# Issuing the reload of a ring slot 24 instead of 40 schedule ticks after the store that empties it

## The chip, the cores and the metric

One NeuronCore of one Trainium2 chip runs the kernel; the other cores are unused. The metric is the device time of one launch in microseconds (us). Three runs of the kernel before gave 402.31, 404.3 and 402.23 us, median 402.31 us.

## The reference

The input `x` is float32 of shape (32, 128, 56, 56). Two normalisations follow each other, and their result is added to `x`:

```python
def _gn(v, G=32, eps=1e-05):              # group norm: 4 channels of one sample
    g = v.reshape(B_, G, C_ // G, H_, W_)
    return ((g - mean(g)) / sqrt(var(g) + eps)).reshape(v.shape)

def _zca_forward(x, weight, bias, groups=16):   # whitening over all samples
    xf = transpose(x, (1, 0, 2, 3)).reshape(C, M)       # M = N*H*W
    xg = (xf - mean(xf, axis=1)).reshape(16, 8, M)
    cov = einsum('gim,gjm->gij', xg, xg) / M + 1e-4 * eye(8)
    e, v = eigh(cov)
    proj = einsum('gik,gk,gjk->gij', v, rsqrt(e), v)    # inverse square root
    return (einsum('gij,gjm->gim', proj, xg).reshape(C, M)) * weight + bias

x = x + _zca_forward(_gn(x), weight, bias)
```

Whitening works on 16 groups of 8 channels. A group's 8 x 8 covariance needs every sample of its channels, so the whole group must have been read before its first output can be computed. All input (51 MB) is read once and all output (51 MB) written once.

## The kernel before

**Groups and the ring.** The kernel goes through the 16 channel groups one after the other. A group's data is a slot of the SBUF buffer `ring`, of 128 partitions (16 samples x 8 channels), two halves of samples `s` = 0 and 1 (`TILES`), and 3136 pixels. The ring has 7 slots (`RING`); group g lies in slot g mod 7. Everything is done in place: the kernel overwrites a slot by the normalised values, later by the output, and stores the output from there. So groups 0 to 6 are loaded into empty slots at the start, and group g from 7 on can be loaded into half s of its slot only when half s of group g - 7 has been stored.

**Work on a group.** VectorE (DVE) takes statistics of 7 chunks of each half (`bn_stats`, L338; chunks 0 to 2 of a half need the first half of the pixels, chunk 3 and later the second) and waits for the load with them. After a few small matrix products the data is normalised (POOL L314, ACT L499), split into two fp16 parts (ACT L511, POOL L322), transposed (DVE L395) and multiplied on TensorE (PE) into the Gram matrix `ps_gram`. A polynomial iteration of 19 small products ("hops", `ps_small`) computes the inverse square root; each hop waits until DVE (L424) or ACT (L530) has read the hop before it. Last come 8 parts of the output per group: 2 matmuls each (`ps_apply`), written to the ring by ACT (L520, `finish`), four parts for each half s.

**The schedule.** Each engine's program is written out by the same loop over ticks. `TICKS = 64` ticks are one group; a list such as `STORE_AT = [222, 256]` says at which tick, counted from the group's own origin, the step with that number is put in the engine's program. `due(LIST, t)` gives the pairs (group, step) for tick t. Ticks are not times: they only set the order of instructions in each engine's queue. Waits on semaphores do the rest.

**The SP queue.** SyncE (SP) issues every data DMA, and nothing else issues any. Groups 0 to 6 are issued without a wait (L294 to L296). Then follows the loop over ticks (L297 to L302), in which loads due at a tick stand ahead of stores:

```python
def load(g, s):        # L271: 8 DMAs of 196 KB; first the first half of the pixels
    if g >= RING:
        sp.wait_ge(out_stored[r][s], 16 * PAIRS * (g // RING))   # 4 store DMAs landed
    for q in range(HALVES): ...
        sp.dma_start(...).then_inc(x_landed[r][s][q], 16)        # L278
def store(g, s):       # L281: 4 DMAs of 392 KB
    sp.wait_ge(out_ready, PARTS * g + PARTS // TILES * (s + 1))  # ACT finished this half
    for a in range(PAIRS):
        sp.dma_start(...).then_inc(out_stored[r][s], 16)         # L285
```

The engine executes its queue in order, so an instruction behind a wait is not issued before the wait ends. Two stores are due per 64 ticks, 34 and 30 ticks apart. `LOAD_AT` places the load of (g + 7, s) 40 ticks after the store of (g, s), which is past the next store. Counting store batches n = 2g + s, SP's order before is store 0, store 1, load 0, store 2, load 1, store 3, load 2 and so on, up to load 17; then the stores up to 31 alone. "Load n" stands in this document for the 8 DMAs that refill what store n emptied.

Of the kernel before, what the change touches and what calls it, by code (L numbers as in the profile page):

```python
# [18 lines left out]
TILES = N * CG // P  # L19
# [6 lines left out]
RING = 7  # L26
# [46 lines left out]
TICKS = 64  # L73
# [20 lines left out]
APPLY_AT = [191, 197, 203, 210, 220, 228, 236, 243]  # L94
FINISH_AT = [196, 207, 208, 220, 223, 236, 240, 254]
STORE_AT = [222, 256]
LOAD_AT = [STORE_AT[s] + 40 - RING * TICKS for s in range(TILES)]
FIRST_TICK, LAST_TICK = -64, TICKS * (GROUPS - 1) + 258

COLS = {}  # L100
# [35 lines left out]
def zca_residual(nc: bass.Bass, x: bass.AP, weight: bass.AP, bias: bass.AP, const: bass.AP, out: bass.AP):  # L136
    with ExitStack() as ctx:
# [119 lines left out]
        def due(places, t):  # L257

            items = places.items() if isinstance(places, dict) else enumerate(places)
            return [((t - a) // TICKS, k) for k, a in items  # L260
                    if (t - a) % TICKS == 0 and 0 <= (t - a) // TICKS < GROUPS]
# [8 lines left out]
        def _(sp):  # L270
# [26 lines left out]
            for t in ticks:  # L297
                for g, s in due(LOAD_AT, t):
                    if g >= RING:
# [375 lines left out]
```

## Time and profile before

| | us |
|---|---|
| median of 3 runs | 402.31 |
| the profiled execution's own time | 402.31 |
| its span, first to last instruction | 400.5 |
| PE busy | 339.3 (85%) |
| DVE busy | 314.5 (79%) |
| ACT busy | 313.8 (78%) |
| POOL busy | 287.9 (72%) |
| the DMA queue of SP, share of the 16 DMA engines | 80.3% |

The profile is of one execution, on the slowest core (here the only one). PE is matmuls, PEld their weight loads, SPq the sequencer of SP, which only issues DMAs. A slice view divides the span into 40 slices of 10 us. "L278" is line 278 of the kernel. A DMA's landing is the time from the start of its issue to the last of its semaphore updates.

### The profile page before, as it was taken

What the parts mean: (1) busy time and instruction counts of PE and PEld (TensorE: products, weight loads), DVE (VectorE), ACT (ScalarE), POOL (GpSimd) and SP (SyncE); (2) the same over time, 40 slices, a digit from 0 to 9 for tenths busy, and PEclk for the clock granted to TensorE, in tenths of its full rate; (3) what the DMA queues carried; (4) which work ended last, traced back from release to release, by engine and by line L of the source; (5) the groups of instructions that cost most, each with busy time, mean ns of one, the idle gap of its engine ahead of it and who ended that gap; (6) DMA issues with size and microseconds to landing.
All of it is one profiled execution on the core that took longest, in us unless ns stands there. A gap on an engine that the chain in (4) does not pass through costs nothing.

```text
span 400.5 us, 8571 instructions
## 1 busy us (share of the span) xinstructions
PE 339.3 (85%) x3202; PEld 214.2 (53%) x3202; DVE 314.5 (79%) x869; ACT 313.8 (78%) x449; POOL 287.9 (72%) x148
## 2 busy tenths in 40 slices
PE   0114366999999999999999999999999999998891
PEld 0013345666656566656565666565656666554450
DVE  2679999899999999999999999999999984531100
ACT  1065565689999999999999999898989898954572
POOL 0059979978888888889898888888888888820000
PEclk9999999999999999999999999999999999999997
DMA  7999999923999999999999999988993535354667
GB/s 224 278 305 293 295 285 291 291 50 142 292 318 314 320 306 313 304 298 316 313 300 297 297 309 315 301 281 292 319 321 121 181 118 180 124 200 160 211 204 279
DMA packets 18890, 103.72 MB, mean 259 GB/s; under 512 B 6432, under 2 KB 6432, under 8 KB 14752
## 3 DMA queue, kind: packets, MB, share of 16 engines
q1 hardware_dynamic: 18848, 103.18, 80.3%
q8 instruction: 25, 0.41, 0.4%
q14 instruction: 17, 0.14, 0.1%
HBM read 51.77 MB, written 51.38 MB: 258 GB/s over the span
## 4 chain that ended last, share of the span: by engine, by line
PE 80%; DVE 8%; POOL 4%; SPq 3%; issue 2%; ACT 1%; DMA 1%; DVEq 0%
PE ps_apply L557 48%; PE ps_small L557 15%; PE ps_gram L557 13%; PE ps_stat L557 4%; POOL hl_ring L322 3%; DVE bn L338 3%; DVE t_ring L395 3%; SPq L278 2%; DMA wb<-in_L_conv_bias_dram 1%; DVE spread_in L405 1%; ACT tz L530 1%; POOL ring L314 1%; DVE pp L424 0%; ACT hl_ring L511 0%; ACT ring L520 0%
## 5 line engine op out<-in xcount | busy, mean ns | idle before, releaser
L322 POOL TENSOR_TENSOR hl_ring<-ring,hl_ring 128x1024 f16<-128x1024 f32 (+1 forms) x96 | 230.8, 2415 | 41.2 <-ACT hl_ring L511 41.2
L557 PE MATMUL ps_apply<-ring,a_t 128*128 128x392 f32 x512 | 202.2, 520 | 0.0
L520 ACT ACTIVATE ring<-ps_apply,fin_add,scale 128x784 f32<-128x784 f32 x128 | 127.4, 995 | 16.6 <-PE ps_apply L557 16.5
L338 DVE BATCH_NORM_STATS2 bn<-ring 128x6 f32<-128x448 f32 x224 | 128.9, 602 | 8.8 <-DMA ring<-in_x_dram 8.8
L511 ACT CAST hl_ring<-ring 128x1024 f16<-128x1024 f32 (+1 forms) x96 | 129.1, 1371 | 6.7 <-POOL ring L314 3.6
L395 DVE STREAM_TRANSPOSE t_ring<-hl_ring 128x1024 f32<-128x1024 f32 (+1 forms) x96 | 119.2, 1242 | 2.9 <-POOL hl_ring L322 2.8
L557 PEld LDWEIGHTS ps_apply<-ring,a_t 128*128 128x128 f32 x512 | 87.3, 190 | 43.3 <-ACT ring L520 2.7
L557 PE MATMUL ps_gram<-t_ring 128*128 128x64 f16 x1568 | 68.5, 200 | 10.8 <-DVE t_ring L395 10.8
L314 POOL TENSOR_SCALAR ring<-ring,y_mul,y_add 128x1024 f32<-128x1024 f32 (+1 forms) x48 | 57.9, 1212 | 23.5 <-DVE y_add L382 23.5
L499 ACT ACTIVATE ring<-ring,y_add,y_mul 128x1024 f32<-128x1024 f32 (+1 forms) x48 | 59.9, 1249 | 7.9 <-DVE y_add L382 7.9
L557 PEld LDWEIGHTS ps_gram<-t_ring 128*128 128x128 f16 x1568 | 58.2, 102 | 14.0 <-DVE t_ring L395 11.3
L424 DVE SCALAR_TENSOR_TENSOR pp<-ps_small,cst 16x16 f32<-16x16 f32 x112 | 17.2, 154 | 39.3 <-PE ps_small L557 38.0
L557 PEld LDWEIGHTS ps_small<-wv 16*16 16x16 f32 x224 | 12.0, 90 | 46.6 <-issue 35.2
L530 ACT COPY wv<-ps_small 16x32 f32<-16x32 f32 x112 | 18.2, 163 | 17.5 <-PE ps_small L557 17.3
L557 PE MATMUL ps_small<-pp,wv 16*16 16x16 f32 (+1 forms) x224 | 23.5, 178 | 3.0 <-DVE pp L424 3.0
L557 PE MATMUL ps_small<-wv 16*16 16x16 f32 x224 | 23.7, 179 | 2.3 <-ACT wv L530 2.3
L557 PE MATMUL ps_small<-wv,pp 16*16 16x16 f32 x192 | 18.9, 172 | 0.0
L492 ACT ACTIVATE root<-ps_stat 128x2 f32<-128x2 f32 x16 | 2.4, 150 | 19.4 <-DVE ps_stat L360 19.3
L557 PEld LDWEIGHTS ps_small<-pp,wv 16*16 16x16 f32 (+1 forms) x224 | 11.8, 89 | 9.3 <-DVE pp L424 4.1
L557 PEld LDWEIGHTS ps_stat<-dr,cst 128*128 128x128 f32 x64 | 10.6, 216 | 8.8 <-DVE dr L377 5.2
L557 PE MATMUL ps_small<-wb,cst 8*128 8x32 f32 x2 | 0.6, 407 | 17.0 <-DMA wb<-in_L_conv_bias_dram 17.0
L557 PE MATMUL ps_stat<-dr,cst 128*128 128x1 f32 x64 | 9.6, 253 | 4.8 <-DVE dr L377 4.8
(59 smaller groups left out, 199.7 us busy)
## 6 DMA issues: line engine op xcount, KB each, us to landing
ring<-in_x_dram SPq DMA_DIRECT2D x256, 196.0 KB, 4.3
out_dram<-ring SPq DMA_DIRECT2D x128, 392.0 KB, 4.9
cst<-const_dram SPq DMA_DIRECT2D x1, 380.0 KB
wb<-in_L_conv_weight_dram SPq DMA_DIRECT2D x1, 0.5 KB
wb<-in_L_conv_bias_dram SPq DMA_DIRECT2D x1, 0.5 KB
```

The costliest lines, as they stand in the source:

```text
L278: sp.dma_start(ring[a::PAIRS, r, s, px], x_dram[g, s][:, a::PAIRS, px]).then_inc(x_landed[r][s][q], 16)
L314: nc.gpsimd.tensor_scalar(y, y, y_mul[:, i, s:s + 1], y_add[:, i, s:s + 1], ALU.mult, ALU.add).then_inc(y_pool_ready, 1)
L322: nc.gpsimd.tensor_tensor(hl[:, :, 0], ring[:, g % RING, s, px], hl[:, :, 1], ALU.subtract).then_inc(l_ready, 1)
L338: nc.vector.bn_stats(bn[:, g % 2, s, c, :], ring[:, g % RING, s, c * BN:(c + 1) * BN]).then_inc(bn_done, 1)
L395: nc.vector.transpose(words(t_ring[:, i % T_RING, 0:n]), words(hl_ring[:, i % HL_RING, 0:n])).then_inc(t_ready, 1)
L405: nc.vector.tensor_scalar(spread_in[:, g % 2, s], id8w[:, g], y_mul[:, g % STAT_RING, s:s + 1], None, ALU.mult)
L424: nc.vector.scalar_tensor_tensor(out=pp[:, e], in0=s_m[e], scalar=POLY[it][1], in1=ai[:, CW * it:CW * (it + 1)], op0=ALU.mult, op1=ALU.add ...
L499: nc.scalar.activation(y, y, ACT.Identity, bias=y_add[:, i, s:s + 1], scale=y_mul[:, i, s:s + 1]).then_inc(y_act_ready, 1)
L511: nc.scalar.copy(hl_ring[:, i % HL_RING, 0:width(p), 1], ring[:, g % RING, s, px]).then_inc(h_ready, 1)
L520: nc.scalar.activation(ring[:, g % RING, s, px].rearrange("p (a b) -> p a b", a=2), ps_apply[:, i % 2 * 2:i % 2 * 2 + 2, 0:BANK], ACT.Iden ...
L530: nc.scalar.copy(dst, src).then_inc(solve_read[e], 1)
L557: return nc.tensor.matmul(out_, lhsT, rhs, start=start, stop=stop, skip_group_check=True)
```

## The change

One constant differs. The load of (g + 7, s) is put 24 ticks after the store of (g, s) in SP's queue. That is before the next store, which is due 34 or 30 ticks after it. SP's order becomes store 0, load 0, store 1, load 1, store 2, load 2, and so on up to load 17. The waits, the DMAs and all other engines' programs are unchanged.

```diff
 STORE_AT = [222, 256]
-LOAD_AT = [STORE_AT[s] + 40 - RING * TICKS for s in range(TILES)]
+LOAD_AT = [STORE_AT[s] + 24 - RING * TICKS for s in range(TILES)]
```

## Rows read from the trace of the kernel before

**Rows 1.** The page: engines, slices of the span, and DMA.

```profile
PE 339.3 (85%) x3202; PEld 214.2 (53%) x3202; DVE 314.5 (79%) x869; ACT 313.8 (78%) x449; POOL 287.9 (72%) x148
PE   0114366999999999999999999999999999998891
DMA  7999999923999999999999999988993535354667
```

**Rows 2.** Chain that ended last, merged: start us, us, what.

```profile
297.77 0.99 PE ps_small L557 x14
...
318.43 0.96 PE ps_small L557 x14
```

**Rows 3.** Waits of SP's queue: us in total, times, longest us.

```profile
SPq L285 <- ACT ring L520: 89.6, 20, 12.8
```

**Rows 4.** Timeline of SP (start us, us, instruction): whole, then short windows.

```profile
12.35 48.00 SPq L278 DMA_DIRECT2D ring<-in_x_dram  x74
...
88.05 14.40 SPq L285 DMA_DIRECT2D out_dram<-ring  x8
...
99.27 2.00 SPq L285 DMA_DIRECT2D out_dram<-ring  x3
...
102.50 6.69 SPq L278 DMA_DIRECT2D ring<-in_x_dram  x8
109.24 3.77 SPq L285 DMA_DIRECT2D out_dram<-ring  x4
...
235.26 3.75 SPq L285 DMA_DIRECT2D out_dram<-ring  x4
...
278.53 3.84 SPq L285 DMA_DIRECT2D out_dram<-ring  x4
282.42 5.87 SPq L278 DMA_DIRECT2D ring<-in_x_dram  x8
288.34 108.13 SPq L285 DMA_DIRECT2D out_dram<-ring  x52
...
365.86 3.19 SPq L285 DMA_DIRECT2D out_dram<-ring  x4
...
382.55 8.56 SPq L285 DMA_DIRECT2D out_dram<-ring  x8
```

**Rows 5.** Fourth store DMA of batches 0, 2, 14, 19, 31: start us; then its landing.

```profile
L285 SPq DMA_DIRECT2D out_dram<-ring x1: 1146/1146/1146, 90.2 to 90.2; - x1
DMA to landing us min/median/max: 6.1/6.1/6.1
...
L285 SPq DMA_DIRECT2D out_dram<-ring x1: 1470/1470/1470, 111.5 to 111.5; - x1
DMA to landing us min/median/max: 6.6/6.6/6.6
...
L285 SPq DMA_DIRECT2D out_dram<-ring x1: 932/932/932, 238.1 to 238.1; - x1
DMA to landing us min/median/max: 4.8/4.8/4.8
...
L285 SPq DMA_DIRECT2D out_dram<-ring x1: 1167/1167/1167, 291.0 to 291.0; - x1
DMA to landing us min/median/max: 5.2/5.2/5.2
...
L285 SPq DMA_DIRECT2D out_dram<-ring x1: 1158/1158/1158, 395.3 to 395.3; - x1
DMA to landing us min/median/max: 4.6/4.6/4.6
```

**Rows 6.** Fourth and eighth load DMA of the program, issued from 0.74: start; landing.

```profile
L278 SPq DMA_DIRECT2D ring<-in_x_dram x1: 592/592/592, 2.7 to 2.7; - x1
DMA to landing us min/median/max: 3.2/3.2/3.2
...
L278 SPq DMA_DIRECT2D ring<-in_x_dram x1: 592/592/592, 5.3 to 5.3; - x1
DMA to landing us min/median/max: 3.9/3.9/3.9
```

**Rows 7.** DVE's timeline: first chunk of halves 13 s1, 14 s0, 14 s1, 15 s0, 15 s1.

```profile
273.23 0.58 DVE L338 BATCH_NORM_STATS2 bn<-ring 128x6 f32<-128x448 f32 x1
...
283.34 0.62 DVE L338 BATCH_NORM_STATS2 bn<-ring 128x6 f32<-128x448 f32 x1
...
293.86 0.58 DVE L338 BATCH_NORM_STATS2 bn<-ring 128x6 f32<-128x448 f32 x1
...
304.01 0.62 DVE L338 BATCH_NORM_STATS2 bn<-ring 128x6 f32<-128x448 f32 x1
...
314.52 0.58 DVE L338 BATCH_NORM_STATS2 bn<-ring 128x6 f32<-128x448 f32 x1
315.70 0.16 DVE L424 SCALAR_TENSOR_TENSOR pp<-ps_small,cst 16x16 f32<-16x16 f32 x1 [0.59 <-PE ps_small L557]
```

**Rows 8.** PE's timeline: the product that uses that `pp`; two packages of the warm-up.

```profile
316.17 0.20 PE L557 MATMUL ps_small<-pp,wv 16*8 16x8 f32 x2
...
75.64 2.98 PE L557 MATMUL ps_apply<-ring,a_t 128*128 128x392 f32 x4
...
79.20 1.58 PE L557 MATMUL ps_apply<-ring,a_t 128*128 128x392 f32 x4
```

**Rows 9.** Stretches: PE, PEld, DVE, ACT, POOL busy (count), PE clock, DMA share, GB/s.

```profile
366.00:392.00 26.00, 24.48 (x99) 12.32 (x98) 1.83 (x10) 15.66 (x22) 0.00 (x0) 1.00 0.68 224
392.00:400.50 8.50, 0.21 (x1) 0.00 (x0) 0.00 (x0) 1.00 (x1) 0.00 (x0) 0.73 0.74 261
```

## The prediction, made before the changed kernel was run

> **What bounds the kernel now.** I start with the page. PE is the busiest engine, and from slice 9 to slice 36 its digit is 9 in every slice, while DVE, ACT and POOL have a fifth or more of the span idle [rows 1]. The chain of waits confirms it: from about 75 us it is PE work in a pattern that repeats every group, and the same package of small products starts at 297.77 and at 318.43 [rows 2]. So a group costs 20.66 us, half a group 10.33 us, and PE sets both. A change in SP's queue can touch this only by making data late, or by making the last stores late.
>
> Then I read SP itself. Its waits for finished output are 89.6 us in 20 cases [rows 3]. The timeline shows where they are not: from 102.50 to 288.34 SP issues a load batch and a store batch in turn, almost without a pause [rows 4]. Between batch 2 at 109.24 and batch 19 at 288.34 lie 17 batches, so a turn takes 10.54 us, which is hardly slower than PE's 10.33 us. SP keeps pace, but without reserve. The DMA digit is 9 in most of these slices as well [rows 1]. This is the stretch in which the change acts; behind 288.34 only stores are left.
>
> Finally, how early the data is. The last load is issued from 282.42 to 288.29 [rows 4], and DVE starts on its first chunk at 314.52 [rows 7]. That is a cover of about 26 us, worth 2.5 half groups. The earlier loads have more. The whole question is whether this cover is used up.
>
> **The change, part by part.** Nothing is added or removed; 144 load DMAs, in 18 batches of eight, move ahead of one store batch of four each. The wait in front of load n is for the landing of store n. Before, store n + 1 was issued between the two, and by the time SP came to the load, store n was down: load 0 was issued at 102.50, store 0 landed at 90.2 + 6.1 = 96.3 [rows 4, 5]. Now store n is the instruction right in front of the wait, so SP stands still until the store it has just issued is down. Queued behind this wait are the 8 DMAs of load n and then store n + 1, whose own data is ready meanwhile. DVE waits for the loads; nobody but later loads waits for the stores. SP's turn becomes a sum of three terms in series:
>
> 1. Store batch, start of issue to last landing. The batches that are issued straight behind a load are the ones to look at, as the load's tail is still moving. Batch 2: 111.5 + 6.6 - 109.24 = 8.9 us, the longest; batch 14: 238.1 + 4.8 - 235.26 = 7.6 us, the shortest; the 16 such batches, of which these and batch 19 are shown, average 8.1 us [rows 4, 5]. Batch 19 has a load in front and none behind, as every store will have it after the change: 291.0 + 5.2 - 288.34 = 7.9 us. I take 7.9. The lower bound is a store with empty queues, batch 31: its fourth starts at 395.3, a good 2 us after the first, and lands in 4.6, so I use 7.0 us; the upper one is 8.9.
> 2. The wait's end to the next issue: 0.1 us, an estimate; no wait of this kind is in the trace. Zero is the lower bound, 0.3 the upper.
> 3. Eight load DMAs. On a queue that isn't jammed 74 of them took 48.00 us, 0.65 each, so 5.2 us [rows 4]. The 5.87 to 6.69 us of the load batches before contain the back pressure of the stores in front, which will be gone. Bounds 5.1 and 5.5.
>
> The sum is 13.2 us a turn, with bounds of 12.1 (no effect at all, as shown below) and 14.7 (load 17 would be 37 us late, 438 us). This is longer than the 10.33 us in which PE finishes half a group, so SP falls behind by nearly 3 us each turn. DMA has no part in this: it moves less per us than before.
>
> Now the arrival. Store 0 is issued at 88.05 as before and lands at 96.3, so load 0 starts at 96.4, six us earlier than before. Store 1 was issued at 99.27 before [rows 4], but now SP gets to it only at 101.6, and from there on it never waits for ACT. Load n starts at 96.4 + 13.2 n. Its first half of pixels lands with its fourth DMA: on an empty queue that is 2.7 + 3.2 - 0.74 = 5.2 us after the start [rows 6], plus 0.1 to the waiting engine, so 5.3. Against the time at which DVE took that chunk before [rows 7]:
>
> - load 13 (group 13, s1): 268.0 + 5.3 = 273.3, wanted 273.2: on the edge;
> - load 14: 281.2 + 5.3 = 286.5, wanted 283.3: 3.2 late;
> - load 15: 299.7, wanted 293.9: 5.8 late;
> - load 16: 312.9, wanted 304.0: 8.9 late;
> - load 17: 320.8 + 5.3 = 326.1, wanted 314.5: 11.6 late.
>
> These are positions against the old schedule, so they do not add up: the last one contains the others. The second half of load 17 lands at 5.3 + 3.9 - 0.74 = 8.5 after its start [rows 6], 3.2 us after the first half, and is wanted three chunks and 4.4 us after it, so it does not bind.
>
> Does DVE's lateness reach PE? DVE's queue holds, right behind the stalled chunk, the read of a hop (L424). Before, DVE stood idle 0.59 us there until PE had made the product [rows 7], and PE used the result at 316.17, 0.3 us after the read ended [rows 7, 8]. So 0.9 us of the lateness is swallowed and the rest stops PE, which executes in order: 10.7 us. PE had no idle time to win it back, and everything from load 17 to the end follows at its old distance. Late stores do not add to it: after load 17 SP has 14 stores left, starting at 326.0. Two store batches in a row can start 5.4 us apart (8.56 us for two, less 3.2 us for the second's own issue), against a new one each 10 us, so store 27, issued at 365.86 before and wanted at 376.6 now, comes at about 326.0 + 9 x 5.4 = 374.6 [rows 4]. The backlog is gone by then, and the last store follows the last output as before.
>
> The sum: 402.3 (the profiled execution's own time, 1.8 us over its span, and equal to the median) + 10.7 = 413.0 us. Each 0.1 us of SP's turn counts 17 times, 1.7 us; that is where the range comes from.
>
> The Trainium skill (DMA: Bandwidth & Descriptors, section Rules for kernel authors) speaks against this change in general: issue a DMA early and wait on its semaphore late, so that the fixed cost overlaps. Before, another batch of issues stood in that gap; now nothing does. The trace agrees that the landing is long (7.9 us for a batch), and the sum rests on that row.
>
> **The rivals.**
>
> *The cover holds.* If the turn is at most (315.4 - 5.3 - 96.4) / 17 = 12.57 us, load 17 arrives within DVE's slack and nothing changes: 402.3 us. That needs store batches of 7.3 us. For it: a store into empty queues takes 7.0 us [rows 5], the queues will be emptier than before, and reads and writes may overlap in the tail. Against it: the load in front is issued in 5.2 us and needs 8.5 us to land [rows 6], so each store still begins behind 3.3 us of moving loads, just as batches 2 to 19 did, and none of those was below 7.6. This is the rival on the other side: not slower. The same page (section Anatomy of one DMA) gives 2.0 us plus bytes at 436 GB/s for a DMA of another issuing path; as an estimate by that page a batch of 1.6 MB would take 5.7 us, a turn 11.0 us, and the time would stay 402.3 us. The rows of stores, 7.0 to 8.9 us, say otherwise.
>
> *PE's clock falls in the pauses.* PE's stops are new: about 3 us at each half of groups 14 and 15. In the profile the granted clock is 1.00 while PE works to 392 and averages 0.73 over the rest, when PE is idle [rows 9], and before 79 us four output matmuls took 2.98 instead of 1.58 us [rows 8], so PE then ran at half speed (1.2 instead of 2.4 GHz). If a pause lets the clock fall, the loss after the first three is hidden, as PE waits for the next load anyway; after the last arrival two such packages at half speed cost 2 x 1.4 us more: 413.0 + 2.8 = 415.8, and up to 10 more if it stays low longer. Against it: each pause is short, and PE works flat out between them. The Trainium skill (TensorE: Matmul & The Clock Gate, section Part 1) has the clock at half rate after idling, which rows 8 and 9 bear out; whether pauses of 3 us are enough no row shows.
>
> *Nothing is waited for, and the loads come earlier.* Load 0 starts six us sooner, and stores and loads no longer compete. If that relieved something PE depends on, the time could fall a little, to 401. But PE is busy without a break there [rows 1], so it has no wait for DMA that could go.
>
> **How the numbers follow.** SP's turn binds with PE's clock kept: 0.72, 413.0 us, own range 405 to 423 (turns of 12.8 to 13.8 us). The clock falls as well: 0.12, 415.8 us. The cover holds: 0.13, 402.3 us. Faster: 0.03. The predicted time is the likeliest case's. The range is 402 to 424: the forecast's own range, drawn down to the case without a change, which alone has more than one chance in ten; left out are turns above 13.9 us, a clock that stays low, and a gain. About 0.5%, 2 us, is what a measurement of this kernel tells from no change; the chances are faster 0.03, same 0.12, slower 0.85.
>
> **What would show it.** Right: SP's timeline alternates store batch, a gap of 4 to 5 us, load batch, with a turn of 13.2 us; load 17 starts near 321; DVE's `bn` chunks wait for `ring<-in_x_dram` in about four places of 3 us from 286 us on and nowhere earlier after 50 us; PE's digits fall to 6 or 7 in slices 28 to 32 and return to 9. Wrong: turns of 12.5 us or less and no such waits (the cover held), store batches far from 7.9 us (then the size is off by 17 times the difference), matmuls of the tail at 2.98 us a package (the clock), or a gap between the last output and the last store (the backlog did not clear).

## The result, and the profile after

The changed kernel is slower. Four runs took 415.48 to 425.04 us, median 418.7, against 403.31 us for the kernel before in the same series; the ratio is 1.035 with a 95% interval of 1.027 to 1.043. In this series and in its repeat below one run, of 425.04 and of 423.0 us, lay over 1.5% above the fastest; it is left out of the ratio, and no trace shows what made it longer. A fifth, profiled execution took 416.91 us for a span of 415.1. Forecast were 413.0 us and a range of 402 to 424.

PE's digits and the DMA's on the page of the kernel after:

```profile
PE 348.4 (84%) x3202; PEld 218.7 (53%) x3202; DVE 314.5 (76%) x869; ACT 314.8 (76%) x449; POOL 287.7 (69%) x148
PE   0115266999999999999999999989997999999991
DMA  7999999536678667876779677877678699984667
```

Against [rows 1], DMA has dropped from 9 to mostly 6 to 8 in the stretch of the reloads: the same bytes go at a slower pace. PE keeps its 9 until slice 26 (of 40, each 10.4 us here) and dips to 8 at slice 27 and to 7 at slice 31. The cause stands in SP's timeline of the kernel after (start us, us, instruction), to be laid beside [rows 4]:

```profile
88.77 3.23 SPq L285 DMA_DIRECT2D out_dram<-ring  x4
97.00 5.03 SPq L278 DMA_DIRECT2D ring<-in_x_dram  x8
102.08 4.06 SPq L285 DMA_DIRECT2D out_dram<-ring  x4
110.64 5.03 SPq L278 DMA_DIRECT2D ring<-in_x_dram  x8
115.70 3.71 SPq L285 DMA_DIRECT2D out_dram<-ring  x4
...
315.88 3.77 SPq L285 DMA_DIRECT2D out_dram<-ring  x4
323.88 5.03 SPq L278 DMA_DIRECT2D ring<-in_x_dram  x8
```

A store batch ends at 106.14 and the next load begins at 110.64: for 4.5 us SP does nothing but wait for that store to land. From a load to the next store there is no pause (102.03 to 102.08). Load 0 starts at 97.00 and load 17 at 323.88, so a turn takes 13.35 us, where before it was (282.42 - 102.50) / 17 = 10.58 us [rows 4]. Seventeen turns cost 47 us more; since load 0 starts 5.5 us earlier, load 17 starts 41.5 us later. About 26 us of that were cover.

DVE's timeline of the kernel after shows where the cover ends. These are the first chunks of halves 13 s1, 14 s0, 14 s1, 15 s0 and 15 s1; the bracket is DVE's idle time before the instruction and what ended it:

```profile
276.34 0.63 DVE L338 BATCH_NORM_STATS2 bn<-ring 128x6 f32<-128x448 f32 x1 [2.35 <-DMA ring<-in_x_dram]
...
290.70 0.62 DVE L338 BATCH_NORM_STATS2 bn<-ring 128x6 f32<-128x448 f32 x1
...
303.53 0.63 DVE L338 BATCH_NORM_STATS2 bn<-ring 128x6 f32<-128x448 f32 x1 [0.25 <-DMA ring<-in_x_dram]
...
316.54 0.63 DVE L338 BATCH_NORM_STATS2 bn<-ring 128x6 f32<-128x448 f32 x1 [3.15 <-DMA ring<-in_x_dram]
...
329.61 0.63 DVE L338 BATCH_NORM_STATS2 bn<-ring 128x6 f32<-128x448 f32 x1 [1.16 <-DMA ring<-in_x_dram]
```

Against [rows 7] they are 3.1, 7.4, 9.7, 12.5 and 15.1 us late. The last figure is the whole loss: the span grew by 14.6 us. The waits for loads add up to only 6.9 us, because DVE spent the rest waiting for PE, which stood still too, or ran at half clock. Half 14 s0, at 290.70, waited for no load at all. PE's timeline of the kernel after has the stop and what follows it:

```profile
277.08 0.20 PE L557 MATMUL ps_small<-pp,wv 16*8 16x8 f32 x2 [1.45 <-DVE pp L424]
...
291.22 2.98 PE L557 MATMUL ps_apply<-ring,a_t 128*128 128x392 f32 x4
...
294.97 1.58 PE L557 MATMUL ps_apply<-ring,a_t 128*128 128x392 f32 x4
...
318.41 0.21 PE L557 MATMUL ps_small<-pp,wv 16*16 16x16 f32 x2 [2.95 <-DVE pp L424]
```

And so do its stretches (us, busy of PE, PEld, DVE, ACT and POOL with counts, PE's granted clock, DMA share, GB/s):

```profile
250.00:277.60 27.60, 25.91 (x261) 16.16 (x258) 23.71 (x65) 24.19 (x37) 23.19 (x13) 1.00 0.75 243
277.60:294.70 17.10, 16.86 (x89) 9.40 (x87) 9.95 (x30) 10.71 (x14) 10.67 (x5) 0.50 0.81 266
294.70:318.60 23.90, 20.70 (x206) 13.08 (x206) 19.39 (x55) 19.58 (x28) 17.95 (x9) 1.00 0.72 228
318.60:322.00 3.40, 3.40 (x16) 1.63 (x14) 2.31 (x6) 2.35 (x4) 0.86 (x1) 0.50 0.96 345
322.00:366.00 44.00, 42.99 (x431) 26.70 (x429) 30.59 (x86) 40.14 (x58) 36.45 (x19) 1.00 0.89 308
```

From 277.6 to 294.7 the clock is at half (1.2 instead of 2.4 GHz), and again from 318.6 to 322.0. This is not added to the loss here: the chunk at 303.53 and the two behind it still had to wait for their loads, and the clock is back before the last of them. The repeat below tests this.

### The profile page after: what moved, and what is told of

It reads as the page before. It is cut to its first block, busy times and chain, and to the rows that moved or that the text cites. A ratio compares the mean times of both kernels' runs of the same rounds, so it can differ in the third digit from the quotient of the medians.

```text
span 415.1 us, 8571 instructions
## 1 busy us (share of the span) xinstructions
PE 348.4 (84%) x3202; PEld 218.7 (53%) x3202; DVE 314.5 (76%) x869; ACT 314.8 (76%) x449; POOL 287.7 (69%) x148
## 4 chain that ended last, share of the span: by engine, by line
PE 67%; SPq 9%; DVE 8%; DMA 8%; POOL 3%; issue 2%; ACT 1%; DVEq 0%
PE ps_apply L557 41%; PE ps_small L557 12%; PE ps_gram L557 10%; SPq L278 6%; DMA out_dram<-ring 5%; PE ps_stat L557 3%; DVE bn L338 3%; POOL hl_ring L322 3%; DVE t_ring L395 2%; SPq L285 2%; DMA wb<-in_L_conv_bias_dram 1%; DMA ring<-in_x_dram 1%; DVE spread_in L405 1%; POOL ring L314 1%; ACT tz L530 1%
## 5 line engine op out<-in xcount | busy, mean ns | idle before, releaser
L557 PE MATMUL ps_apply<-ring,a_t 128*128 128x392 f32 x512 | 208.8, 534 | 0.0
L557 PEld LDWEIGHTS ps_apply<-ring,a_t 128*128 128x128 f32 x512 | 89.6, 195 | 44.9 <-issue 3.9
L557 PE MATMUL ps_gram<-t_ring 128*128 128x64 f16 x1568 | 69.4, 201 | 10.8 <-DVE t_ring L395 10.8
L557 PEld LDWEIGHTS ps_gram<-t_ring 128*128 128x128 f16 x1568 | 59.1, 103 | 14.0 <-DVE t_ring L395 11.3
L557 PEld LDWEIGHTS ps_small<-wv 16*16 16x16 f32 x224 | 12.1, 91 | 48.2 <-issue 36.8
L557 PE MATMUL ps_small<-pp,wv 16*16 16x16 f32 (+1 forms) x224 | 23.5, 178 | 7.6 <-DVE pp L424 7.6
L557 PEld LDWEIGHTS ps_small<-pp,wv 16*16 16x16 f32 (+1 forms) x224 | 11.8, 89 | 14.2 <-DVE pp L424 9.1
```

Of the source, the lines that this page charges most:

```text
L557: return nc.tensor.matmul(out_, lhsT, rhs, start=start, stop=stop, skip_group_check=True)
```

## The experiments

The theory: a load right behind its own store makes the landing of the store, SP's issue of the load and nothing else one serial turn of 13.3 us; SP loses 2.8 us a turn; the loss shows only after some 25 us of cover are gone. Against it stood, in turn: every moved load costs a fixed share, by contention or otherwise; only the place of the last loads matters; the order of loads and stores is bad in itself; PE's clock is the cost.

**The changed kernel again.** No edit.

> The changed kernel once more. The turn of SP (start of load 0 to start of load 17, over 17) sets when load 17 starts, and the end follows it one for one: theory says that a turn within 0.1 us of the first profile's 13.35 us gives a time within 2 us of 416.9, and that the difference of the two times is the difference of the two starts of load 17 within 1 us. Rival, the falling TensorE clock costs time of its own: then the time differs by another amount than load 17's start does, and follows how long the granted clock was at half.

417.31 us in the profiled execution, median 416.88 of 4, ratio 1.031 (1.025 to 1.037). The turn was 13.32 us, load 17 started at 324.2, 0.3 us later than in the first profile, and the time was 0.4 us longer. That the two differences agree means little, as they are so small: load 17 landed faster here, and its first chunk came at 329.53, 0.1 us earlier than in the first profile. What counts is the clock: it was at half for 10.2 us instead of 20.5 in the same stretch, and the time was no shorter. The time goes with the last load, not with the time at half clock.

**Eight loads near, ten late; and the reverse.** `g < 11` stands for the first kernel and `g >= 11` for the second:

```diff
+LOAD_LATE_AT = [STORE_AT[s] + 40 - RING * TICKS for s in range(TILES)]
...
                 for g, s in due(LOAD_AT, t):
-                    if g >= RING:
+                    if g >= RING and g < 11:
                         load(g, s)
+                for g, s in due(LOAD_LATE_AT, t):
+                    if g >= RING and not g < 11:
+                        load(g, s)
```

> Only loads 0 to 7 (groups 7 to 10) stand right behind their store, loads 8 to 17 stand one store later as in the kernel before. Theory (the cover is used up turn by turn): load 8 starts near 203 us, from there SP goes on at 10.5 us a turn, load 17 starts near 298 us and its first half lands near 305, before DVE wants it at 314.5: no loss, 402 to 404 us. Rival (each load moved costs its share, by disturbed engines or a disturbed DMA): 8 of 18 loads are moved, so 8/18 of 15 us, 409 us.

> Only loads 8 to 17 (groups 11 to 15) stand right behind their store, loads 0 to 7 as in the kernel before. Theory: load 8 starts near 182 us, load 17 at 182 + 9 x 13.35 = 302 us, first half landed at 307.5, before it is wanted at 314.5: no loss, 402 to 404 us. Rival (each load moved costs its share): 10/18 of 15 us, 411 us. Rival (what counts is that the last loads, those of groups 14 and 15, wait right behind their store): the whole loss, 417 us.

The medians of 10 runs each were 403.39 and 403.15 us beside 403.22 for the kernel before: ratios 0.999 (0.996 to 1.002) and 0.9995 (0.997 to 1.003). Eighteen near loads cost 15 us, but eight of them cost nothing and the other ten cost nothing. SP did fall behind in both; its timeline has the last load, first in the kernel with the first eight near, then in the one with the last ten near:

```profile
300.01 7.84 SPq L279 DMA_DIRECT2D ring<-in_x_dram  x8
```

```profile
301.81 5.48 SPq L279 DMA_DIRECT2D ring<-in_x_dram  x8
```

Expected were 298 and 302, against 282.4 before [rows 4]. Delays of 18 and 19 us vanish in the cover. A fixed price per load (409 and 411 us) is out, and so is the theory that the last loads' place decides (417 us).

**Fourteen loads near.** As above with `g < 14`.

> Loads 0 to 13 (groups 7 to 13) stand right behind their store, loads 14 to 17 as in the kernel before. Theory: load 13 starts near 270.5 us, load 14 near 283, load 17 three turns of 10.6 us later near 315, its first half lands 7 us after that, at 322 against 314.5 wanted: 7.5 less 0.5 to 0.9 us of slack, 409 us (407 to 411). Rival (each load moved costs its share): 14/18 of 15 us, 414 us. Rival (only the last loads' position counts): 402 us.

Median 413.68 us of 4 runs, 412.38 in the profiled execution, ratio 1.025 (1.018 to 1.032). This is more than the 407 to 411 expected. DVE's timeline of this kernel (the same line of code is L342 here) shows the first chunks of 14 s0 and 14 s1:

```profile
291.49 0.63 DVE L342 BATCH_NORM_STATS2 bn<-ring 128x6 f32<-128x448 f32 x1 [5.67 <-DMA ring<-in_x_dram]
...
303.60 0.58 DVE L342 BATCH_NORM_STATS2 bn<-ring 128x6 f32<-128x448 f32 x1
```

The latest load is not load 17 but load 14, which at the change of order gets two store batches ahead of it: it starts at 284.7, and its chunk is 8.1 us later than before. I had reckoned with load 17. The other 1.6 us arise behind it: the chunks are 12.1 us apart instead of 10.5 [rows 7], and in PE's timeline of this kernel a package there takes nearly twice its time while DVE no longer waits for any load:

```profile
293.36 0.23 PE L561 MATMUL ps_small<-pp,wv 16*16 16x16 f32 x2 [5.50 <-DVE pp L428]
293.43 0.21 PE L561 MATMUL ps_small<-wv,pp 16*16 16x16 f32 x2
293.57 2.98 PE L561 MATMUL ps_apply<-ring,a_t 128*128 128x392 f32 x4
```

One package at 2.98 instead of 1.58 us and a Gram piece at 1.03 instead of 0.65 make 1.8 us; the granted clock was at half from 290.7 for 6.8 us. So the half clock is a likely cause of the 1.6 us. That was tried next.

**Useless matmuls against the fall of the clock.** Into fourteen loads near: 11 products of no use behind `var_average(14)`, later 5 behind `var_average(13)`.

```diff
+            def filler(n, i):
+                pe.wait_ge(out_ready, i - 1)
+                for _ in range(n):
+                    product(ps_apply[:, i % 2 * 2, 0:392], k_("avg"), cst[:, 0:392])
...
                     var_average(g)
+                    if g == 13:
+                        filler(5, 81)
```

> As first_14_near, and 11 matmuls of no use (128 x 392, float32, into a PSUM bank that is free then; some 4.2 us at full clock) stand in PE's queue where PE stood idle for 5.50 us, from 287.86 to 293.36, in that kernel's profile. There the granted clock fell to half at 290.7 for 6.8 us, four output matmuls took 2.98 instead of 1.58 us, and the next halves came 12.1 us after each other on DVE where 10.5 is usual: 1.6 us of the time. Theory (the fallen clock costs these 1.6 us because no later load hides them): the clock stays at full, the profiled time falls by 1.6 us to 410.8 if load 14 lands at the same time, and DVE's first chunks of group 14 are 10.5 us apart. Rival (PE's catch-up, not its clock, takes the 1.6 us): the distance stays 12.1 us, the time 412.4 us.

> first_14_filled had its useless matmuls one group too late, where PE had no pause (they cost 7 us there), and each took two passes, 0.79 us, twice what I had reckoned. Here 5 of them, 3.9 us, stand where PE stands idle 5.5 to 6.4 us, behind the product of `var` of group 13 and before the hop that waits for the delayed DVE. Theory (the half clock costs 1.6 us in first_14_near, because the loads behind it no longer hide them): the pause shrinks to about 2 us, the clock stays at full, DVE's first chunks of group 14 come 10.5 instead of 12.1 us apart, and the end is 1.6 us nearer to the landing of load 14. Rival (the catch-up is limited by something else than the clock): the distance stays 12.1 us or so. Third possibility: the clock falls all the same, then the distance stays as well and the question stays open.

The first of the two missed the pause by one group, as its successor's expectation says, and reads as another experiment: the 11 products, 7.5 us in its PE timeline (0.68 us each, not 0.79), stood in a stretch where PE is never idle. They took the median from 413.68 to 419.58 us (6 runs; ratio 1.041, 1.036 to 1.046), and DVE's chunk 15 s1 came at 330.96 instead of 324.22. PE time there goes to the end nearly one for one, which confirms that PE is the bound.

The second: 413.19 us (4 runs, 1.024, 1.018 to 1.030), no different, and its chunks lay 11.8 us apart. Its clock had fallen before, at 281.7, behind a pause of 1.91 us, and was back at 291.9. So the clock was at full where the other kernel had it at half, and yet nothing was won. PE's timeline of this kernel shows why:

```profile
294.67 3.54 PE L561 MATMUL ps_apply<-cst 128*128 128x392 f32 x10
298.14 0.21 PE L561 MATMUL ps_small<-pp,wv 16*16 16x16 f32 x2
```

DVE's read of the hop (L428) began at 296.47 and took 0.12 us, so PE could have gone on at about 296.6; the five useless products held it until 298.14. Their 1.5 us took the place of what the clock had cost. What that was can be read from PE's way from this `ps_small<-pp,wv` row to the third such row behind it, the same work in all kernels:

| kernel | from, to | us | clock at half |
|---|---|---|---|
| before | 285.44, 293.08 | 7.64 | no |
| five products in the pause | 298.14, 305.79 | 7.65 | no |
| eleven products a group later | 293.16, 302.23 | 9.07 | until 296.3 |
| fourteen loads near | 293.36, 302.83 | 9.47 | until 297.5 |

At full clock the way takes as long behind a pause as in the kernel before, so it is the half clock, and no other catching up, that costs the fourteen-near kernel 1.8 us on PE and 1.6 us at DVE's next half. A filling that would win them back without costing as much itself was not found.

**One load in two with a store in between.**

```diff
-LOAD_AT = [STORE_AT[s] + 24 - RING * TICKS for s in range(TILES)]
+LOAD_AT = [STORE_AT[s] + 33 - RING * TICKS for s in range(TILES)]
```

> The load is put 33 ticks after the store: SP's order becomes store 1, store 2, load 1, load 2, store 3, store 4, load 3, load 4 (load 0 right behind store 0, ahead of store 1). The odd load has one store in between, the even one has a load in between but no store. Theory (what costs is that SP stands still while the store in front lands and nothing else is in its queue): in both cases eight or four issues lie between a store and its load, so SP stands still 1 us or less, a pair of turns takes the 21 us that DMA needs, and the time is 402 to 404 us. Rival (a load must have another store in front of it, because of reads and writes in the DMA engines): half of the loads lack it and lose 2.8 us a turn, 9 x 2.8 = 25 us, just the cover: 402 to 406 us, but SP's timeline then shows turns of 23.5 us a pair instead of 21.

Median 403.6 us of 10 beside 403.51: 1.000 (0.997 to 1.003). SP's timeline of this kernel:

```profile
189.94 8.33 SPq L285 DMA_DIRECT2D out_dram<-ring  x8
198.31 11.95 SPq L278 DMA_DIRECT2D ring<-in_x_dram  x16
210.31 9.02 SPq L285 DMA_DIRECT2D out_dram<-ring  x8
```

Two stores, two loads, 20.4 us for the two turns, where the rival wanted 23.5. The second load of a pair has no store between itself and its own, but eight load DMAs, and that serves as well. What is needed is other work in the queue while the store lands; of the two kinds tried either will do.

**The changed order with stores in halves.** The store becomes 8 DMAs of 196 KB with a semaphore for each half of the pixels, and the load's halves wait for them one by one:

```diff
-                if g >= RING:
-                    sp.wait_ge(out_stored[r][s], 16 * PAIRS * (g // RING))
                 for q in range(HALVES):
+                    if g >= RING:
+                        sp.wait_ge(out_stored[r][s][q], 16 * PAIRS * (g // RING))
...
-                for a in range(PAIRS):
-                    sp.dma_start(out_dram[g, s][:, a::PAIRS, :], ring[a::PAIRS, r, s, :]).then_inc(
-                        out_stored[r][s], 16)
+                for q in range(HALVES):
+                    px = slice(q * HALF, (q + 1) * HALF)
+                    for a in range(PAIRS):
+                        sp.dma_start(out_dram[g, s][:, a::PAIRS, px], ring[a::PAIRS, r, s, px]).then_inc(
+                            out_stored[r][s][q], 16)
```

> The changed order is kept (load n right behind store n), but a store is 8 DMAs of 196 KB, first the first half of the pixels, and each half of the load waits only for the same half of the store. The same bytes are moved; 72 more issues of 0.6 us. Theory (the cost is the standstill for the last landing): the first half of the store is down about 6 us after the store's first issue, so the standstill shrinks from 4.5 us to about 1, a turn is 11 to 12 us, load 17 starts before 301 us and is landed in time: 402 to 404 us. Rival (the cost is in the order itself, loads and stores alternating on the DMA engines): a turn stays at 13.3 us or grows with the extra issues, 417 us or more.

Median 403.57 us of 10, ratio 1.001 (0.998 to 1.004): the whole loss is gone with the order unchanged. SP's timeline of this kernel:

```profile
192.01 5.24 SPq L288 DMA_DIRECT2D out_dram<-ring  x8
197.38 5.32 SPq L279 DMA_DIRECT2D ring<-in_x_dram  x8
202.75 5.16 SPq L288 DMA_DIRECT2D out_dram<-ring  x8
207.98 5.76 SPq L279 DMA_DIRECT2D ring<-in_x_dram  x8
...
288.26 5.72 SPq L279 DMA_DIRECT2D ring<-in_x_dram  x8
```

The pause in front of these loads is 0.1 us, and over all 18 loads it is 0.05 to 1.75 us, 0.4 on average, where it was 3.7 to 5.4. Load 17 starts at 288.26, with a turn of 11.3 us over all. Alternating loads and stores is not bad in itself; the standstill is.

**Two stores in between.** `+ 72` in place of `+ 24`.

> The load is put 72 ticks after its store, past two further stores, half a group later than in the kernel before. Theory: SP's turn stays at 10.4 us, each load is issued some 7 to 10 us later than before, and the cover of 25 us takes that: 402 to 403 us, no chunk waits for its load. Rival (an early load is worth something by itself, the earlier the better): a loss of some us, 405 to 412.

Median 404.87 us of 10, ratio 1.002 (0.999 to 1.005): no difference that can be told. Load 17 starts at 291.7, 9 us later than before, and no chunk waits for a load after 86 us. Being 9 us earlier had no value of its own.

**Loads of whole rows in the changed order.**

```diff
-HALVES = 2
+HALVES = 1
```

> The changed order with loads of 4 DMAs of 392 KB (all pixels of a partition at once) instead of 8 of 196 KB. Theory A (a turn is the sum of the store's landing and of the load's issue, 5.1 us): the issue of four takes 3.2 to 3.8 us, so a turn is 1.5 us shorter, 11.9 us, load 17 starts near 299 and is complete near 308: little or no loss, 402 to 404 us. Theory B (a turn is the moving of 3.2 MB at 300 GB/s, 10.7 us, plus about 2.6 us in which the DMA engines run empty): the store only starts earlier and stands longer behind the load, the turn stays at 13.2 us, load 17 is complete 8.5 us after its start instead of the first half after 5.3, and the loss grows by 3 us: 418 to 421 us.

Median 426.33 us of 4, ratio 1.058 (1.053 to 1.063), slower than both theories said. SP's timeline of this kernel:

```profile
91.69 3.25 SPq L285 DMA_DIRECT2D out_dram<-ring  x4
100.15 2.49 SPq L278 DMA_DIRECT2D ring<-in_x_dram  x4
...
195.23 2.49 SPq L278 DMA_DIRECT2D ring<-in_x_dram  x4
197.77 2.64 SPq L285 DMA_DIRECT2D out_dram<-ring  x4
...
208.77 2.49 SPq L278 DMA_DIRECT2D ring<-in_x_dram  x4
```

The load's issue falls from 5.03 to 2.49 us, yet the turn stays at 13.5 us (17 of them from 100.15 to 329.6): the store is issued 2.5 us sooner and lands 10.9 instead of 8.2 us after its start. Theory B holds: a turn is the moving of 3.2 MB plus the time in which the queues run empty. The changed kernel's trace shows the empty time directly: in the turn of store 1 the DMA engines' busy share is 0.96 from 102.08 to 108.50 us, 0.11 from there to the issue of load 1 at 110.64, and 0.00 from then to 112.00. Whole rows also moved more slowly where only loads were in the queue (256 GB/s from 5 to 60 us, 291 in the kernel before), so the edit changed more than the issue; within a turn, though, the store landed 2.7 us later for an issue 2.5 us shorter. The sum of the prediction came near because its landing term was read from stores behind loads of this same kind; with another issue of the loads that term changes too. The 426 us follow from the arrival of the last chunk, 339.25 against 329.61: 3.1 us because store 0 and so load 0 come later (whole rows also delay the first groups, which I had left out), 2.5 us from 17 turns that are 0.15 us longer, 4.0 us because DVE waits for whole rows.

**Keeping PE's clock up in the start of the kernel before.** The runs of the kernel before lie in two bands, as the expectation says. Edits: useless products behind the last Gram pieces and first hop of group 0 (`filler(3)`, `filler(5)`, `filler(2)`), then `filler(2)`, `filler(4)`, `filler(2)` and one product behind each of eight hops.

> The kernel before, with 10 matmuls of no use (128 x 392, float32, ps_apply, before its first use) in PE's queue in the pauses of 2.23, 4.08 and 1.60 us at 42.6, 45.8 and 50.2 us. The runs of the kernel before fall into two bands, 402.0 to 403.6 and 404.9 to 405.9; in the profiles at hand the granted clock came up at 78.5 to 80 us in the executions of 402.3 to 403.3 us and at 82.5 to 84.2 us in those of 404.4 to 405.1. Theory (the time at which PE's clock comes up sets the start): busy 7.3 us more before 52 us, PE comes up earlier, output matmuls from 75.6 us on take 1.58 us a package at once, the bands merge, and the time falls to 398 to 401 us. Rival (in that stretch PE falls back to half speed or never comes up, as it has many short pauses): the two bands stay, 402 to 405 us.

> The kernel before with 8 useless matmuls in PE's pauses before 52 us and one more behind every second hop of group 0 (8 places from 52 to 68 us). In before_warm_start the clock was at full from 46.5 to 56.7 us and then at half until 84.1, so PE's pauses after 52 us let it fall. Theory: with the pauses filled it stays at full from 47 us on, the first output packages take 1.58 instead of 2.98 us, and the slow band of 405 us vanishes: 399 to 402 us. Rival (PE still falls back in this stretch): the useless products then cost 1.5 us each at half speed and the time is 405 us or more.

Medians of 12 runs each: 404.3 us, ratio 1.0015 (0.999 to 1.004), and 404.87 us, ratio 1.003 (1.001 to 1.006). Neither helps; the rivals hold. A stretch at full and one at half clock in each, with 10 products first, then with the further eight:

```profile
46.50:56.70 10.20, 8.40 (x87) 5.11 (x84) 9.27 (x22) 4.49 (x7) 7.58 (x5) 1.00 1.03 321
56.70:84.10 27.40, 21.77 (x213) 15.39 (x210) 24.35 (x68) 17.30 (x27) 23.99 (x12) 0.50 0.74 236
```

```profile
44.70:72.00 27.30, 21.93 (x238) 13.15 (x237) 27.17 (x65) 15.94 (x24) 24.01 (x13) 1.00 0.94 302
72.00:78.90 6.90, 6.22 (x48) 3.93 (x44) 5.38 (x17) 4.33 (x6) 6.51 (x3) 0.51 0.75 240
```

With more filling the clock stays up for 27 us, and falls just before the output matmuls, which need it. None of the kernels tried is measurably faster than the one before.

## Why the prediction was right, and where its steps were off

**Cover and turn.** The serial turn, its growing distance to PE's pace and the point at which the cover ends came nearly as worked out. DVE's first wait for a load is at 13 s1, which the prediction had on the edge; it came 3.1 us late. The signs named beforehand were less exact: not four waits of 3 us from 286 us on but waits of 2.35, 0.25, 3.15 and 1.16 us from 276 us on, and none at 14 s0, where PE at half clock was late itself; and PE's digits fell at slices 27 and 31 alone. The 8, 10, 14 and 18 near loads (nothing, nothing, 10 us, 15 us) show the threshold, and the stores in halves show that the standstill is the cause.

**The terms.** The forecast was 413.0 and the profiled execution 416.9 us. The 3.9 us are made up thus:

- the turn, 13.35 instead of 13.2 us, 17 times: 2.5 us. In it the store batch took 8.18 us on average (batches 1 to 17) and not 7.9. The row of batch 19 [rows 5] was one execution of one batch; the mean of the 16, 8.1, stood beside it and would have been nearer. The wake-up after the landing took 0.02 us, not 0.1, and the loads 5.03 instead of 5.2, or 5.1 with the step to the next store;
- load 0 at 97.0 instead of 96.4: 0.6 us, because store 0 came at 88.77 and not at 88.05;
- the landing of load 17's first half, 5.7 instead of 5.3 us: 0.4 us. Its second half took 9.3 instead of 8.5 us and was down just as DVE came to it at 333.22;
- DVE's slack swallowed 0.5 us and not 0.9: 0.4 us.

The median of the series, 418.7, is another 1.8 us above the profiled execution, and the kernel before had 403.31 there and not 402.31; the sum speaks of the profiled executions alone. The lower end that the prediction gives for turns of 12.8 us, 405, is 406 by its own working.

**What a turn consists of.** The prediction said that DMA has no part in it. This is the step that failed, though it did little harm to the number: whole-row loads halved SP's issue and left the turn as it was (13.49 against 13.35 us), because the store then landed later by as much. DMA moves less per us over a turn, as the prediction said, but how fast it moves sets when the store lands. The lower bound for the load's issue was therefore no bound of the turn.

**The clock.** Rival and forecast are both in the trace: the clock fell in the pauses, and it cost nothing that can be told in the changed kernel, since the loads behind hid it, as that rival's reckoning assumed for all but the last pause. The 2.8 us expected of the last pause did not come: at the last chunk, 329.61, PE paused for 0.26 us, and the clock stayed up. That the profiled 416.9 us lie nearer to this rival's 415.8 than to 413.0 is chance. The rival was right about the fall and wrong about its price. The Trainium skill (TensorE: Matmul & The Clock Gate, section Part 1) lets PE fall to half rate when idle; the rows agree in that the clock falls around pauses, at 277.6 behind one of 1.45 us and at 318.6 behind one of 2.95 us.

**The rival that the cover holds** needed turns of 12.57 us; two profiles gave 13.35 and 13.32. The Trainium skill's rule to issue early and wait late (DMA: Bandwidth & Descriptors, section Rules for kernel authors) gave the right sign. Here it can be said more closely: eight load DMAs in front of the wait do as well as a store batch (403.6 us beside 403.51).

**The end.** The backlog of stores cleared in time: the last batch was issued at 407.56, at once behind the last output at 407.53, and landed about 7 us later, as in [rows 5].

## What to carry to other kernels

Do not put a load that refills a buffer right behind the store that empties it, on the same queue: the queue then stands still for a landing each time, here some 4.4 us of a turn of 13.3. Whether this costs anything is a matter of accumulation: multiply the turn's excess over the compute's pace by the number of turns and compare it with the head start of the loads; below that the time does not move at all, above it each microsecond counts. If the order must be so, split the store and the wait, so that the first part has landed when the last is issued.

## What the runs showed of the hardware that was not expected

The time of the kernel before has two bands, 402 to 403.6 and 404.1 to 406.5 us. The profiles tie them to the moment at which TensorE comes up to full clock in the start. The trace's records of the granted clock begin at this moment. Rows for the time ahead of it print a clock of 1.00, but four output matmuls still take 2.98 us there [rows 8]. The first record lies at 78.5, 78.8 and 79.3 us in executions of 402.3, 403.0 and 403.3 us, and at 82.8, 83.6 and 84.2 us in executions of 404.5, 404.4 and 405.1 us (kernels of the same steady stretch). In the late ones the second package of four output matmuls takes 2.98 us too. In the kernel before and in the one with two stores in between, the first package starts at 75.64 and 75.62 us and the third at 81.63 and 83.67: 2.0 of the 2.2 us between these two spans arise there, from the clock. Such differences between two runs are of the size of the effects that one would like to measure here.

How long PE paused does not by itself tell whether the clock falls. After a long stretch of busy PE it fell right behind pauses of 1.45 us (changed kernel) and 1.91 us (five useless products), and stayed up behind pauses of 1.31 us (whole rows), 1.51 us (eleven useless products) and 1.85 us (the changed kernel again). A stretch at half clock lasted 3.4, 6.8, 10.2 or 17.1 us, with PE busy for most of it.
